# Routing pieces, the first group piece and the GpSimd additions in a new order

### Which function is being tuned?

```python
x = x + conv_block(layernorm_over_channels(x))   # sign, 3x3 conv, bn, rprelu, sign, 1x1 conv, bn, rprelu
t = to_tokens(x)                                 # 32 * 3136 tokens of 64 channels
h = layernorm(t)
probs = softmax(h @ gate_w + gate_b); idx = argmax(probs); prb = max(probs)      # 8 experts
pos = (cumsum(one_hot(idx), axis=0) * one_hot(idx)).sum(-1) - 1
kept = pos < C                                   # capacity 1.25 * tokens / 8
buf[idx, pos] = h                                # kept tokens alone
y = relu(buf @ w1 + b1) @ w2 + b2                # per expert, 64 -> 256 -> 64
t = t + y[idx, pos] * prb * kept
x = from_tokens(t)
```

### What does the change do?

`vector_clear` is new: ahead of each addition of a pass, GpSimd also waits until a certain routing piece of VectorE in that chunk is done (piece 16 at c = 0, piece 1 at c = 2, piece 4 at c = 3, the fourth scaling to be done at c = 4, piece 9 at c = 5, piece 13 at c = 6). On VectorE, piece 9 (offsets by expert) goes from the middle of chunk 5 to its end, piece 10 from the end of chunk 5 to the front of chunk 6, and pieces 11 and 12 follow one another behind line 1250. On TensorE, the first group piece of chunk 6 goes from ahead of the spread and the pointwise product to behind them. No arithmetic is added or removed.

```diff
--- before.py
+++ after.py
@@ -474,6 +474,17 @@
                     pool.tensor_copy(BB[b, g, 2 * KT], last[:, e:E] if h else last[:, e:e + 1].to_broadcast([C, m])).then_inc(s_bb, 1)
                     pool.wait_ge(s_bb, k + 3)
 
+            def vector_clear(c, rou, old):
+
+                if old and c == 0:
+                    wait_apart(pool, s_rr, old.n + 1)
+                if rou and c == 2:
+                    wait_apart(pool, s_sh, rou.n + 1)
+                if rou and c in (3, 5, 6):
+                    wait_apart(pool, s_route, rou.n * NROUTE + ROUTE_AT[{3: 5, 5: 10, 6: 14}[c]])
+                if rou and c == 4:
+                    wait_apart(pool, s_sl, rou.n * SLICES + SLICES - 1)
+
             def add_block(p, j):
 
                 wait_apart(pool, s_q2, p.n * NCH + j + 1)
@@ -501,6 +512,7 @@
                             wait_apart(pool, s_pad, sca.n * 16 + 16)
                         scatter_tiles(sca, (c - 1) * TILES // (NCH - 1), c * TILES // (NCH - 1))
                     if late:
+                        vector_clear(c, rou, sca)
                         add_block(late, j)
 
             def run(i, odd):
@@ -731,8 +743,6 @@
                                       S1[:, con.odd, c * CHUNK_ROWS + dy:(c + 1) * CHUNK_ROWS + dy, dx:dx + W],
                                       start=t == 0, stop=t == TAPS - 1)
                         last.then_inc(s_cv, 1)
-                    if rou and c == 6:
-                        group_piece(rou, 0)
                     if norm:
                         if c == 1:
                             pe.wait_ge(s_r1, norm.n + 1)
@@ -742,6 +752,8 @@
                         pe.wait_ge(s_s2, late.n * NCH + j + 1)
                         wait(pe, s_z2, late.n * NCH + j)
                         mm(PW[:, 0:CW], WB[:, TAPS, :], S2[:, (late.odd + j) % 2, :], start=True, stop=True).then_inc(s_pw, 1)
+                    if rou and c == 6:
+                        group_piece(rou, 0)
                     if for_rows:
                         for g in range(NG):
                             if group_slot[g] != rows_slot:
@@ -1233,7 +1245,7 @@
                     if old and c == 0:
                         route(old, 14)
                     if rou and c >= 2:
-                        route(rou, {2: 0, 3: 2, 4: 5, 5: 8, 6: 11}[c])
+                        route(rou, {2: 0, 3: 2, 4: 5, 5: 8, 6: 10}[c])
                     if rou and c == 5:
                         scale_rows(rou, 4)
                     if first:
@@ -1256,8 +1268,10 @@
                                                op0=ALU.add, op1=ALU.mult).then_inc(s_r1, 1)
                     if old and c == 0:
                         route(old, 15)
-                    if rou and c >= 3:
-                        route(rou, {3: 3, 4: 6, 5: 9, 6: 12}[c])
+                    if rou and c in (3, 4, 6):
+                        route(rou, {3: 3, 4: 6, 6: 11}[c])
+                    if rou and c == 6:
+                        route(rou, 12)
                     if rou and c == 4:
                         scale_rows(rou, 1)
                     if late:
@@ -1268,7 +1282,7 @@
                     if old and c == 0:
                         route(old, 16)
                     if rou and c >= 2:
-                        route(rou, {2: 1, 3: 4, 4: 7, 5: 10, 6: 13}[c])
+                        route(rou, {2: 1, 3: 4, 4: 7, 5: 9, 6: 13}[c])
                     if rou and c in (3, 4):
                         scale_rows(rou, 0 if c == 3 else 2)
                     if rou and c == 4:
```

### What does the profiler show before the change?

One profiled execution on the slowest core, in us unless ns is written; L12 is line 12 of the kernel. 1 busy time (PEld: TensorE's weight loads), 2 busy tenths in 40 slices (PEclk: granted clock), 3 DMA queues, 4 the chain that ended last, 5 costly groups with the idle time before them and its releaser, 6 DMA issues.

```text
span 2079.0 us, 40865 instructions
## 1 busy us (share of the span) xinstructions
PE 1654.2 (80%) x10341; PEld 880.9 (42%) x10341; DVE 1482.2 (71%) x3641; ACT 1206.3 (58%) x4066; POOL 1048.5 (50%) x1052
## 2 busy tenths in 40 slices
PE   7998888888888878775058888888888888878884
PEld 1344433443333434443034444555555445445453
DVE  3488878878887878888135666787677777777675
ACT  3687877777777877765035554655455454455451
POOL 2116655655676656667524444554444444444442
PEclk7898989988899989886579999999999999999896
DMA  9136766554557554442164555777777677777786
GB/s 240 40 97 145 176 165 157 150 142 117 148 149 135 139 133 108 108 112 78 59 191 142 145 147 144 193 219 244 226 234 230 220 236 225 228 222 228 227 247 221
DMA packets 302207, 351.64 MB, mean 169 GB/s; under 512 B 48452, under 2 KB 252452, under 8 KB 295940
## 3 DMA queue, kind: packets, MB, share of 16 engines
q1 hardware_dynamic: 260644, 264.23, 47.2%
q0 software_dynamic: 41120, 85.81, 13.3%
q10 hardware_dynamic: 320, 0.33, 0.1%
HBM read 179.70 MB, written 180.01 MB: 173 GB/s over the span
## 4 chain that ended last, share of the span: by engine, by line
PE 37%; issue 16%; DVE 14%; another core or an unknown queue 11%; POOL 8%; ACT 6%; DMA 4%; SPq 2%; ACTq 1%; POOLq 0%; DVEq 0%
PE bank L821 9%; PE bank L831 8%; POOL pairs_by_group L490 6%; PE bank L812 3%; PE bank L730 3%; POOL X L484 3%; PE bank L692 2%; PE bank L839 2%; PE bank L789 2%; PE bank L740 2%; DMA X<-weights_by_group 2%; PE bank L763 2%; ACT X L975 2%; DVE Z L1250 1%
## 5 line engine op out<-in xcount | busy, mean ns | idle before, releaser
L521 POOL DMA_INDIRECT results_by_pair<-X,PAIRNO x462 | 461.2, 998 | 542.1 <-ACT X L980 420.6
L490 POOL DMA_INDIRECT pairs_by_group<-ROWS,idx x400 | 435.4, 1088 | 133.2 <-issue 113.9
L821 PE MATMUL bank<-X 64*128 64x256 f32 x1848 | 287.7, 432 | 60.6 <-issue 28.7
L975 ACT ACTIVATE X<-bank,X 128x256 f32<-128x256 f32 x693 | 284.6, 474 | 76.2 <-PE bank L821 58.9
L968 ACT ACTIVATE X<-bank 128x256 f32<-128x256 f32 x231 | 90.5, 392 | 389.9 <-remote 238.1
L484 POOL TENSOR_TENSOR X<-Z,X 128x448 f32 (+1 forms) x112 | 137.0, 1223 | 308.9 <-DVE Z L1266 290.9
L831 PE MATMUL bank<-X 128*64 128x256 f32 x1848 | 276.3, 424 | 6.9 <-ACT X L985 6.9
L812 PE MATMUL bank<-ident,X 128*64 128x128 f32 x1848 | 159.3, 294 | 145.5 <-DMA X<-weights_by_group 69.2
L821 PEld LDWEIGHTS bank<-X 64*128 64x128 f32 x1848 | 180.3, 200 | 114.7 <-issue 103.3
L730 PE MATMUL bank<-S,WB 128*128 128x448 bf16 x1008 | 227.9, 374 | 0.0
L1289 DVE TENSOR_SCALAR X<-bank,X 128x256 f32<-128x256 f32 x231 | 111.1, 481 | 131.8 <-PE bank L821 63.3
(11 more groups left out here) (209 smaller groups left out, 3006.5 us busy)
## 6 DMA issues: line engine op xcount, KB each, us to landing
X<-weights_by_group SPq DMA_DIRECT2D x231, 258.5 KB
X<-pairs_by_group SPq DMA_DIRECT2D x231, 134.0 KB
pairs_by_group<-PAD SPq DMA_DIRECT2D x15, 1742.0 KB
X<-in_x_dram SPq DMA_DIRECT2D x16, 1568.0 KB
block_output<-X SPq DMA_DIRECT2D x112, 224.0 KB, 1.9
ROWS<-block_output SPq DMA_DIRECT2D x16, 1568.0 KB
Z<-results_by_pair SPq DMA_DIRECT2D x16, 1568.0 KB
out_dram<-ROWS SPq DMA_DIRECT2D x16, 1568.0 KB
```

Of the source, the lines that this page charges most:

```text
L490: pool.indirect_dma_start(rows, bass.IndirectOffsetOnAxis(ap=idx[0:m, p.odd, k:k + 1], axis=0), ROWS[0:m, p.odd, k, :], None).then_inc(s_s ...
L521: pool.indirect_dma_start(done, bass.IndirectOffsetOnAxis(ap=PAIRNO[:, u, j:j + 1], axis=0), RES[:, u, j, :], None,).then_inc(s_back[u], 16)
L821: mm(hidden(q), WR[b, ring, q // 2 * P:(q // 2 + 1) * P], XT[b, ring % 2, :], start=True, stop=True).then_inc(s_h, 1)
L975: last = A(HB[:, ring % 2, q, :], hidden(q), ACT.Relu, bias=WR[:, ring, at:at + 1])
```

### How long did it take before?

| what | value |
|---|---|
| time, median of 3 runs | 2082.57 us (2075.05 to 2087.02) |
| profiled execution: its time / its span | 2080.89 us / 2079.0 us |
| busy PE / DVE / ACT / POOL | 1654.2 / 1482.2 / 1206.3 / 1048.5 us |
| in the stretch 526 to 584 us (58 us): PE / DVE / ACT / POOL | 50.34 / 48.71 / 43.19 / 35.82 us |
| granted clock of TensorE, 526 to 584 us | 0.88 |
| granted clock of TensorE, 1100 to 2079 us | 0.91 |
| last pass of the pipeline ends by | about 1014.7 us (line 1201's last start) |

### Did it help?

New time over old: 1.0089, so slower.

The median went from 2078.07 us (9 runs of the kernel before on the same chip) to 2096.08 us (9 runs). The ratio is 1.0089, with a 95% interval of 1.006 to 1.0119. The profiled execution took 2103.1 us, its span is 2101.3 us. Ratios and intervals come from the runs in the faster of two states that executions show, and so need not be the quotients of the medians beside them.

What follows compares the result with a forecast made beforehand. The prediction took handovers between TensorE and VectorE to bound the pass. Half of VectorE's 4.5 us relief, taken as 2.1 us, over 15 passes gave 32 us and a forecast of 2051 us, range 2022 to 2081.

Steps and rivals of the forecast that it cites:

- The strongest way to the other side: Held additions become TensorE's last wait, 1.5 us in each of 15 passes, giving 2105 us; slower by over 0.5%: chance 0.12.
- What bounds the kernel: Pipeline half: a pass of about 58 us is set by short handovers between TensorE and VectorE, no engine being full.
- What the change removes in chunks 2 and 3: VectorE's lines 1102 and 1119, stretched beside GpSimd's additions: 1.2 us removed in chunk 2 and 0.9 in chunk 3.
- Of the 4.5 us that VectorE is relieved of in a pass I take half as reaching the pass: Whole pass: half of VectorE's relief shortens it, taken as 2.1 us, or 32 us over 15 passes.
- The 2.4 us at the end of chunk 6: VectorE's line 1151 starts just behind the addition's end; holding the addition removes about 2.4 us where this occurs.
- The delay of chunk 6's addition falls into slack: Waiting for piece 13 delays TensorE about 1.4 us, mostly within its idle time of up to 3.0 us for ScalarE's squares.
- The first group piece and the order, counted as nothing: Moving it off the spread's way ends VectorE's 1.04 us wait, but piece 10 fills that place: nothing counted.

### Why was the prediction wrong?

The forecast was 2051 us, faster; the kernel takes 2096.08 us, slower by 0.9%. The strongest way to the other side was named beforehand, with 2105 us: held additions become what TensorE waits last for. That is what happened, and above all in chunks 2 and 4, where the waits had been counted as pure gain.

**The main cause.** Holding the additions of chunks 0, 2, 3, 4 and 5 until a piece of VectorE's routing is done makes TensorE wait for x + conv, and the pass is set by TensorE's and VectorE's turns on each other. In the new order, with chunk 6's wait alone the kernel took 0.9934 (0.9897 to 0.9971) of the time before; with all six waits, which adds just these five, 1.0089 (1.006 to 1.0119). Also without chunk 6's wait, the five took the order's 0.9977 to 1.0148, but at a lower clock (0.867 to 0.876 of the upper level over the whole execution, against 0.876 to 0.888 for the kernel before beside it), so that not all of this is shown to be waiting. In some eleven passes of the profile after, TensorE's rows waited 79.1 us for the addition, against 31.3 before, and VectorE waited 65.2 us for the convolution behind them, against 32.8. Most of TensorE's longer wait took the place of waits for ScalarE, which fell from 47.1 us to 4.3; what is left over is a pass of 59.60 us instead of 58.22. The clock does not explain it: with the order alone and no wait, a pass took 58.53 us at the same busy time of TensorE, 50.4 us. The waits of chunks 2 and 4 alone gave 1.0052 (1.0012 to 1.0091), and for these two additions TensorE waited 23.7 and 19.2 us in eleven passes of the changed kernel, against 4.1 and 4.0 before. For those of chunks 3 and 5 it waited 2.8 us and nothing; what the waits of chunks 0, 3 and 5 cost by themselves was not measured. GpSimd's scatters, which stand behind the held additions, are not what came late: ScalarE's wait for them to land fell from 15.0 to 6.5 us.

**What bounds the kernel: right.** The pass was read as set by handovers and not by a full engine. VectorE's busy time fell by 28.4 us and the kernel got slower, which fits that reading.

**What the change removes in chunks 2 and 3: right in mechanism, but not as a gain.** The stretched lines went from medians of 1.81 and 1.09 us to 0.57 and 0.19, as counted for one operation. Over their 16 times they had lost 12.5 and 10.9 us, 0.8 and 0.7 us a pass and not 1.2 and 0.9, and some of the stretch only moved: the comparison of logits behind the held addition of chunk 2 went from a median of 0.56 us to 1.15. The Trainium skill's GPSIMD Engine Reference, section Key points, says that GpSimd contends with VectorE's instructions in a 2-port perf mode or with two SBUF inputs. The two stretched lines have two SBUF inputs each, and this case agrees: 1.81 against 0.57 us beside an addition. The step that failed is the one behind it, "Of the 4.5 us that VectorE is relieved of in a pass I take half as reaching the pass". No net gain of it reached the pass, because the relief was bought with the addition's time. The stretch cost VectorE 1.24 us in the longer of the two lines, about the addition's own 1.15; the wait costs the addition the whole piece in front of it. It started 1.4 us later in chunk 2, 1.1 in chunk 3 and 1.9 in chunk 4 (means over eleven passes), and TensorE was waiting for it there: 2.50 us idle in one pass's chunk 2, against 0.86 before. The forecast asked for the addition's slack in chunk 6 alone, and took the others for free. (Half of 4.5 is 2.25 and not the 2.1 us that the sum used; that would have moved it by 2 us, to 2049.)

**The 2.4 us at the end of chunk 6: wrong cause.** Line 1151, which takes TensorE's counts by group into the routing, was said to start just behind the addition's end because of the addition. With the addition held behind the piece, in the order of before, the line still had 8 such waits, 13.2 us in all, against 8 and 21.0 before; with the new order and no addition held, it had 3, of 3.8 us; its sister line waited 4.74 us with no addition near. So about half of the counted 4.5 us is not shown to be the addition's, and it was counted in every pass, where the 21.0 us are 1.3 us a pass. This agrees with the Trainium skill too: SBUF — State Buffer, section Who interferes with whom, says that a VectorE instruction with at most one SBUF input, outside the 2-port modes, does not contend with GpSimd, and this line reads one input from a PSUM bank. The profile names no releaser for these waits, but the trace's semaphore events do: they end with a signal of TensorE. At the wait that was read, the signal came at 563.71 us, 3.6 us behind the end of the product's record. What made it late is open.

**The delay of chunk 6's addition falls into slack: right on balance.** The forecast had it start 1.8 us later (564.3 against 562.46) and delay TensorE by about 1.4 us, against ScalarE's squares for which TensorE waited up to 3.0 us. The addition starts 2.3 us later in the mean in the changed kernel (4.12 against 1.81 us). TensorE waits for it, 20.3 us in eleven passes against 3.8, but its wait for those squares, 22.5 us before, is gone; the new order alone had already brought it down to 5.4. Taking this wait out of the changed kernel did not help (1.0148 against 1.0089), and putting it alone on the new order did not hurt (0.9934 against 0.9977): TensorE then waited 16.7 us for this addition, but 5.5 instead of 17.1 for the next one. In both pairs the kernel with the wait is ahead by about half a per cent, but the intervals overlap in both, and each kernel was measured beside the kernel before and not beside its partner, so that it gains is likely and not shown.

**The first group piece and the order, counted as nothing: right as far as it was measured.** The order alone took 0.9977 (0.9939 to 1.0015). The piece put back ahead of the spread gave 1.0109 (1.0062 to 1.0157), which the run with all of the change (1.0089) can't be told from.

### What carries over to other kernels?

When two engines slow each other, compare what the collision costs (here 1.24 us in its longest line, about the addition's 1.15) with what a wait that avoids it costs: the wait reaches to the end of the whole piece in front (the additions started 1.1 to 1.9 us later in chunks 2 to 4), and the loser is whoever waits for the held result. Look up that consumer's idle time at every place where the wait is put, not only at the one that looks worst. Here the wait of chunk 6 on its own cost nothing (0.9934), as TensorE would have waited for something else there, and those of chunks 2 and 4 cost 0.5% (1.0052). And a busy time that falls by 28 us shows that operations got shorter, not that the kernel gains. Before the ends of two profiles are compared, it pays to see where they part: here a slow clock in the first pass moved everything behind it by 10 us or more in three of eight profiles.

### What was not expected of the hardware?

- VectorE has waits, most of them of 1 to 5 us and single ones of up to 18, before operations that read TensorE's counts, although the products had ended by the profile (540.65 us, start at 544.63 us). They come with and without additions near, and with the order alone one of the two lines had 47.2 us of them in 12 waits, against 36.3 in 8 before. The profile calls the releaser "remote". By the trace's semaphore events each of the 18 such waits of VectorE and ScalarE over 0.5 us in the pipeline half of the kernel before ended with a signal that only TensorE gives. The signals came late and together: with all waits in the old order, those for four products whose records end between 540.66 and 544.29 us came between 544.60 and 544.79 us, and ScalarE's line 913, waiting for one of them, started at 544.85 after 2.47 us of idle time. So "remote" is here a wait for TensorE, and the ends of its records, which the profile works out from a model, lie ahead of its signals. What holds the signals stays open.
- A VectorE operation with a single SBUF tensor was not stretched beside an addition: the line that sums `posn` took 0.57 us from 555.19 us, while the addition ran from 555.13 to 556.26 us in the kernel before.
